# x's low halves subtracted by GpSimd, ctx's by VectorE and half of them in the step ahead; GpSimd in pieces of 512 columns

## The edit

The low halves of x are subtracted by GpSimd, in four places of its order, where VectorE did it; those of ctx stay with VectorE. Tiles 0 and 1 of ctx are split and turned in the step ahead (at the start, in `begin`), after the first half of that step's attention; tiles 2 and 3 stay at the start of their own step. GpSimd's `b_add` works on 512 columns at a time, and stands ahead of the last mask. The orders of TensorE, ScalarE and VectorE are changed with it in many places; the diff shows those at the start of a step and those on the halves.

```diff
 X_ORDER = [
     ("x1T", 0), ("x1T", 1), ("x1T", 2), ("x1T", 3), ("x2T", 0), ("x2T", 1), ("x2T", 2), ("x2T", 3), ("qk", 0),
-    ("qk", 1), ("qk", 2), ("qk", 3), ("qk", 4), ("qk", 5), ("qk", 6), ("qk", 7), ("qk", 8), ("qk", 9), ("qk", 10),
+    ("qk", 1), ("qk", 4), ("qk", 5), ("qk", 2), ("qk", 3), ("qk", 6), ("qk", 7), ("qk", 8), ("qk", 9), ("qk", 10),
...
-POOL_B_STEPS = PAIR
+POOL_B_STEPS = PAIR * HALVES
...
# SyncE
             def turn_ctx(q, t):
-                if t == 0 and (not isinstance(q, int) or q > 0):
-                    sp.wait_ge(att_full, q * GROUPS)
+                if t % HALVES == 0 and (not isinstance(q, int) or q > 0):
+                    sp.wait_ge(att_full, q * GROUPS - (GROUPS // 2 if t == 0 else 0))
...
             def step(q):
                 a, ahead, f = stages(q)
-                for t in range(TILES):
+                for t in range(HALVES, TILES):
                     turn_ctx(q, t)
...
                 if ahead and (not isinstance(q, int) or q < PAIRS - 3):
                     load_x_in(q + 3)
                 if a:
+                    for t in range(HALVES):
+                        turn_ctx(q + 1, t)
                     sp.wait_ge(att_full, q * GROUPS + GROUPS)
                     load_ctx(q + 1, 1)
...
                 load_x_in_when(2, 2 * CH)
+                for t in range(HALVES):
+                    turn_ctx(0, t)
...
# TensorE, start of the step
                     a_product(q + 1, 1, 1, 0, xb)
+                b_turn_x1(q, 0, xb)
+                b_turn_x1(q, 1, xb)
+                if a:
+                    a_product(q + 1, 1, 1, 1, xb)
                     a_product(q + 1, 1, 2, 0, xb)
-                b_turn_x1(q, 0, xb)
-                if a:
-                    a_product(q + 1, 1, 1, 1, xb)
+                    a_product(q + 1, 1, 1, 2, xb)
+                    a_product(q + 1, 1, 1, 3, xb)
                     a_product(q + 1, 1, 2, 1, xb)
-                    a_product(q + 1, 1, 1, 2, xb)
-                b_turn_x1(q, 1, xb)
-                if a:
-                    a_product(q + 1, 1, 2, 2, xb)
-                    a_product(q + 1, 1, 1, 3, xb)
-                    a_product(q + 1, 1, 2, 3, xb)
                     a_product(q + 1, 2, 0, 0, xb)
                     a_product(q + 1, 2, 0, 1, xb)
                     a_product(q + 1, 2, 0, 2, xb)
+                    a_product(q + 1, 2, 0, 3, xb)
+                    a_product(q + 1, 1, 2, 2, xb)
+                    a_product(q + 1, 1, 2, 3, xb)
                 b_turn_x1(q, 2, xb)
...
# ScalarE
+                b_half_ctx(0, 0)
+                b_half_ctx(0, 1)
 
             def step(q):
...
-                b_half_ctx(q, 0)
-                b_half_ctx(q, 1)
                 if a:
                     a_exp(q + 1, 1, 0)
...
+                if a:
+                    b_half_ctx(q + 1, 0)
                 if f:
                     f_rstd3(q - 1, steps_f)
...
+                if a:
+                    b_half_ctx(q + 1, 1)
+                if turn:
                     a_soft(q + 2, 0, 1)
...
# VectorE
-
-            def a_half_x(q, t):
-
-                dve.wait_ge(xhi_ready, q * TILES + (t + 1))
-                V.tensor_tensor(half_lo[:, t, :], x_in[:, t, :], half_hi[:, t, :], ALU.subtract).then_inc(xlo_ready, 1)
...
                 if f:
                     stats2_of(q - 1, 0, steps_f)
-                b_half_ctx(q, 0)
-                if f:
                     b_head_moments(q - 1, 1, 1)
-                b_half_ctx(q, 1)
-                if f:
                     b_head_stats(q - 1, 1, steps_f)
+                if a:
+                    a_gate(q + 1, 1, 0)
+                b_half_ctx(q, 2)
+                if f:
                     shift2_of(q - 1, 0)
-                b_half_ctx(q, 2)
+                    b_head_norm(q - 1, 1, steps_f)
                 b_half_ctx(q, 3)
-                if a:
-                    a_gate(q + 1, 1, 0)
                 b_split_lo(q, 0, xb, "x1T")
...
                 b_weights(q, 1, 4, xb)
-                b_weights(q, 1, 5, xb)
+                if a:
+                    b_half_ctx(q + 1, 0)
                 if f:
                     f_shift3(q - 1)
                 b_head_norm(q, 0, steps_b)
+                b_weights(q, 1, 5, xb)
                 if a:
                     a_norm(q + 1, 0, xb)
                     a_norm(q + 1, 1, xb)
                     a_norm(q + 1, 2, xb)
                     a_norm(q + 1, 3, xb)
                     a_mean(q + 1)
+                    b_half_ctx(q + 1, 1)
...
# GpSimd
+            def a_half_x(q, t):
+
+                pool.wait_ge(xhi_ready, q * TILES + (t + 1))
+                G.tensor_tensor(half_lo[:, t, :], x_in[:, t, :], half_hi[:, t, :], ALU.subtract).then_inc(xlo_ready, 1)
+
...
             def b_add(q, b):
 
-                steps = Steps(pool, pool_b, q * POOL_B_STEPS + b)
                 pool.wait_ge(hn_ready, q * PAIR + (b + 1))
-                steps.mark(G.tensor_tensor(hn[:, :, :], hn[:, :, :],
-                                           normw_bc[:, :, :].to_broadcast([P, HALVES, D]), ALU.mult))
-                steps.done()
-                to = x2[:, 2 * b:2 * b + 2, :]
-                was = x1[:, 0:2, :] if b == 0 else to
-                if b == 1:
-                    pool.wait_ge(x1_kept, q + 1)
-                G.tensor_tensor(to, hn[:, :, :], was, ALU.add).then_inc(y_ready, 1)
+                scaled = q * POOL_B_STEPS + HALVES * b
+                for j in range(HALVES):
+                    G.tensor_tensor(hn[:, j, :], hn[:, j, :], normw_bc[:, 0, :], ALU.mult).then_inc(pool_b, 1)
+                for j in range(HALVES):
+                    pool.wait_ge(pool_b, scaled + (j + 1))
+                    if j == 0 and b == 1:
+                        pool.wait_ge(x1_kept, q + 1)
+                    to = x2[:, 2 * b + j, :]
+                    was = x1[:, j, :] if b == 0 else to
+                    last = G.tensor_tensor(to, hn[:, j, :], was, ALU.add)
+                last.then_inc(y_ready, 1)
...
                 b_mask(q, 0, 0)
+                if turn:
+                    a_half_x(q + 2, 0)
+                b_mask(q, 0, 1)
                 if a:
                     a_diff(q + 1, 2)
-                b_mask(q, 0, 1)
                 b_mask(q, 0, 2)
                 b_keep_x1(q)
+                if turn:
+                    a_half_x(q + 2, 1)
                 b_mask(q, 0, 3)
+                if turn:
+                    a_half_x(q + 2, 2)
                 if a:
                     a_diff(q + 1, 3)
                 b_mask(q, 1, 0)
+                if turn:
+                    a_half_x(q + 2, 3)
                 b_mask(q, 1, 1)
                 b_mask(q, 1, 2)
+                b_add(q, 0)
                 b_mask(q, 1, 3)
-                b_add(q, 0)
```

More of the change, by code:

```diff
@@ L977, in step @@
                     prep_last(2)
+                if a:
+                    a_product(q + 1, 3, 1, 1, xb)
                 if f:
@@ L1000, in step @@
                 b_spread_max(q, 0, 2)
+                if f:
+                    f_last(q - 1, 1, 1, xb)
                 if a:
                     a_product(q + 1, 3, 2, 0, xb)
-                    a_product(q + 1, 3, 2, 1, xb)
                 if f:
-                    f_last(q - 1, 1, 1, xb)
                     f_last(q - 1, 1, 2, xb)
-                b_scores(q, 0, 1, xb)
+                b_scores(q, 0, 2, xb)
                 if f:
@@ L1010, in step @@
                 if a:
+                    a_product(q + 1, 3, 2, 1, xb)
+                b_spread_max(q, 0, 3)
+                if a:
                     a_product(q + 1, 3, 2, 2, xb)
-                b_spread_max(q, 0, 3)
-                b_scores(q, 0, 2, xb)
-                if a:
                     a_product(q + 1, 3, 2, 3, xb)
+                b_scores(q, 0, 1, xb)
                 b_values(q, 0, 0, xb)
@@ L1032, in step @@
                     f_last(q - 1, 2, 3, xb)
+                    f_last(q - 1, 3, 0, xb)
+                b_spread_max(q, 1, 2)
+                if f:
+                    f_last(q - 1, 3, 1, xb)
                 b_scores(q, 1, 1, xb)
                 if f:
-                    f_last(q - 1, 3, 0, xb)
-                    f_last(q - 1, 3, 1, xb)
-                b_spread_max(q, 1, 2)
+                    f_last(q - 1, 3, 2, xb)
+                b_spread_max(q, 1, 3)
+                if turn:
+                    a_product(q + 2, 0, 0, 0, xb)
                 if f:
-                    f_last(q - 1, 3, 2, xb)
                     f_last(q - 1, 3, 3, xb)
                 if turn:
-                    a_product(q + 2, 0, 0, 0, xb)
                     a_product(q + 2, 0, 0, 1, xb)
+                    a_product(q + 2, 0, 0, 2, xb)
+                b_scores(q, 1, 2, xb)
+                if turn:
+                    a_product(q + 2, 0, 0, 3, xb)
                     a_product(q + 2, 0, 2, 0, xb)
-                    a_product(q + 2, 0, 0, 2, xb)
-                b_spread_max(q, 1, 3)
```

(132 more changed lines are left out.)

105 lines of the change are left out of this document (34 added, 71 removed).

## What the kernel has to compute

```python
x = layernorm(x + recurrence(x))            # three 512x512 products, then a scan over the tokens
x = layernorm(x + xattn(x, ctx, ctx))       # 8 heads of 64, decay matrix D, causal
x = layernorm(x + x @ (W + lora).T + b)

# recurrence
f_pre, i_pre, h_pre = x @ W_f.T + b_f, x @ W_i.T + b_i, x @ W_h.T + b_h
diff = softplus(-f_pre) - softplus(-i_pre)
log_f, log_i = -softplus(diff), -softplus(-diff)
h[t] = exp(log_f[t]) * h[t-1] + exp(log_i[t]) * g(h_pre[t])      # written with logs and cumulative sums

# xattn
ig, fg = [q, k, v] @ igate_w.T + igate_b, [q, k, v] @ fgate_w.T + fgate_b
log_D = cumsum(log_sigmoid(fg))[s] - cumsum(log_sigmoid(fg))[t] + ig[t]    # -inf above the diagonal
C = (q @ k.T / 8) * exp(log_D - max(log_D))
h = (C / (max(|sum(C)|, exp(-max(log_D))) + 1e-6)) @ v                     # then a norm over each head
```

## The kernel as it stood

| | before |
|---|---|
| median of 3 runs | 1240.02 us (1238.94 to 1243.91) |
| the profiled execution's own time | 1241.16 us |
| its span in the trace | 1239.4 us |
| TensorE (PE) busy | 1158.2 us (93%) |
| VectorE (DVE) busy | 1062.4 us (86%) |
| ScalarE (ACT) busy | 1034.5 us (83%) |
| GpSimd (POOL) busy | 379.5 us (31%) |
| mean granted TensorE clock | 0.974 |

### Profiler output for the unedited kernel

How to read it: one execution, slowest core, us unless ns; L and a number is a source line. 1 busy time by engine, 2 the same in 40 slices (tenths; PEclk the granted TensorE clock), 3 DMA queues, 4 the chain that set the end, 5 groups by cost and what they waited for, 6 DMA issues and landing times.

```text
span 1239.4 us, 25469 instructions
## 1 busy us (share of the span) xinstructions
PE 1158.2 (93%) x7920; PEld 705.1 (57%) x7920; DVE 1062.4 (86%) x2865; ACT 1034.5 (83%) x2200; POOL 379.5 (31%) x434
## 2 busy tenths in 40 slices
PE   7989899999999999999999999999999999998585
PEld 4345556555665755565565655566565556656362
DVE  4667889899898989899898989989898999978664
ACT  5876798989989898998889898988989899886464
POOL 1132333234223323332333323332332332233130
PEclk9999999999999999999999999999999999997697
DMA  7240323433142343414133342314234341310301
GB/s 251 56 91 14 92 67 85 120 83 97 49 124 56 85 118 85 118 34 127 51 98 96 85 118 63 109 52 123 59 85 118 85 118 32 87 52 18 86 1 68
DMA packets 196066, 104.00 MB, mean 84 GB/s; under 512 B 136388, under 2 KB 169156, under 8 KB 196027
## 3 DMA queue, kind: packets, MB, share of 16 engines
q1 hardware_dynamic: 194442, 103.51, 31.1%
q10 hardware_dynamic: 1584, 0.01, 0.1%
HBM read 55.24 MB, written 16.78 MB: 58 GB/s over the span
## 4 chain that ended last, share of the span: by engine, by line
PE 41%; DVE 24%; SPq 10%; issue 10%; ACT 6%; DMA 3%; POOL 1%; DVEq 1%; ACTq 0%; POOLq 0%
SPq L439 10%; PE bank L652 5%; PE bank L654 5%; PE bank L653 5%; DVE x_res L1774 3%; PE bank L818 3%; PE bank L820 2%; PE bank L819 2%; DMA ctxT_lo<-half_lo 2%; PE bank L773 2%; PE bank L775 2%; PE bank L774 2%; DVE wts L1856 2%; PE bank L785 2%; DVE hn L1907 2%
## 5 line engine op out<-in xcount | busy, mean ns | idle before, releaser
L652 PE MATMUL bank<-xT_hi,w_hi 128*128 128x512 f16 x768 | 292.8, 381 | 10.6 <-DVE splus L1750 5.9
L654 PE MATMUL bank<-xT_hi,w_lo 128*128 128x512 f16 x768 | 291.9, 380 | 0.0
L653 PE MATMUL bank<-xT_lo,w_hi 128*128 128x512 f16 x768 | 291.7, 380 | 0.0
L2308 POOL TENSOR_SCALAR_AFFINE_SELECT dec<-dec 128x256 f32<-128x256 f32 x256 | 122.9, 503 | 460.4 <-ACT dec L1279 460.4
L1856 DVE SCALAR_TENSOR_TENSOR wts<-bank,dec 128x384 f32<-128x384 f32 x256 | 134.3, 547 | 34.7 <-PE bank L754 26.4
L1277 ACT ACTIVATE dec<-bank,a_tok 128x256 f32<-128x256 f32 x256 | 122.7, 479 | 22.1 <-PE bank L738 21.6
L2324 POOL TENSOR_TENSOR hn<-hn,normw_bc 128x1024 f32<-128x1024 f32 x31 | 73.9, 2384 | 218.6 <-DVE hn L1909 218.6
L652 PEld LDWEIGHTS bank<-xT_hi,w_hi 128*128 128x128 f16 x768 | 78.1, 102 | 91.3 <-DVE splus L1750 17.7
L1219 ACT ACTIVATE soft<-soft 128x512 f32<-128x512 f32 x192 | 120.6, 629 | 9.1 <-DVE soft L1729 4.9
L654 PEld LDWEIGHTS bank<-xT_hi,w_lo 128*128 128x128 f16 x768 | 75.1, 98 | 91.5 <-issue 1.1
L2297 POOL TENSOR_TENSOR fgate<-splus 128x512 f32<-128x512 f32 x64 | 81.8, 1277 | 141.9 <-DVE splus L1750 132.0
(11 more groups left out here) (188 smaller groups left out, 2755.8 us busy)
## 6 DMA issues: line engine op xcount, KB each, us to landing
x_in<-in_x_dram SPq DMA_DIRECT2D x16, 1024.0 KB, 6.8
x_res<-in_x_dram SPq DMA_DIRECT2D x16, 1024.0 KB, 5.2
ctx_v<-in_ctx_dram SPq DMA_DIRECT2D x64, 256.0 KB, 3.3
out_dram<-y SPq DMA_DIRECT2D x15, 1024.0 KB, 5.6
x<-in_L_attn_W_f_dram SPq DMA_DIRECT2D x1, 1024.0 KB, 6.0
y<-in_L_attn_W_i_dram SPq DMA_DIRECT2D x1, 1024.0 KB, 11.0
hid<-in_L_attn_W_h_dram SPq DMA_DIRECT2D x1, 1024.0 KB, 13.2
y<-in_L_ffn_W_dram SPq DMA_DIRECT2D x1, 1024.0 KB, 12.5
```

What stands on the lines that cost most here:

```text
L652: pe.matmul(to[:, :], hi, xT_hi[:, part, :], start=(part == 0), stop=False)
L653: pe.matmul(to[:, :], hi, xT_lo[:, part, :], start=False, stop=False)
L654: mm = pe.matmul(to[:, :], lo, xT_hi[:, part, :], start=False, stop=(part == CH - 1))
L2308: last = G.affine_select(out=diag, in_=diag, compare_op=ALU.is_ge, fill=0.0, base=0, pattern=[[0, 2], [1, P]], channel_multiplier=-1)
```

## On the chip

The kernel now needs 1.5% less time.

The changed kernel takes 1222.93 us (median of 4 runs, 1221.05 to 1225.4) against 1240.96 us before (4 runs): 18.0 us less, a ratio of 0.9854 with a 95% interval of 0.9826 to 0.9882. The profiled execution took 1223.19 us, its span is 1221.5 us, and the mean granted clock of TensorE is 0.974, as before.

The account below looks back on a forecast made before the run. The prediction held the kernel bound by TensorE where the change acts. It took a third to a half of 27 us of two waits, 9 to 12 us, and 1240 - 9 gave 1231 us, with a range of 1213 to 1248 us.

Parts of the forecast that it names:

- TensorE bounds the steady step: In a steady step of about 71 us TensorE is busy 69.5 us; only its idle time and small gaps can be won.
- the 1.4: In a steady step, the 1.4 us in which TensorE stands idle, which the prediction said can be won.
- half of the transposes leave the start of the step: On the DMA queue, half of ctx's eight transposes move a step ahead, and TensorE's 0.4 us wait for them goes.
- some 5 us: At the step's start on the DMA queue, the time that leaves this stretch with half of ctx's transposes moved ahead.
- The size, 9 us: Over the whole run, the gain taken from 1240 us to give 1231, the low end of 9 to 12 us.
- the share of the two waits: TensorE's waits for low halves of x1 and ctx, 16.7 and 10.1 us a run: a third to a half won.
- the rest move to other waits: What is not won of the 27 us reappears in other waits, since TensorE is full behind them.
- The work moved is not itself on the path: In a steady step, the four subtractions taken from VectorE, about 2.9 us, do not themselves set the time.
- The way to the slower side: x's low halves queue behind GpSimd's masks; transposes 2 us late cost 12 steps x 1.5 = 18 us, giving 1249; less likely.
- GpSimd at about 28 us a step: GpSimd's busy time rises from 23.3 us by four subtractions of x of 1.28 us each, 5.1 us.

## Looking back

### Why the prediction was right in its direction and too small

The kernel went from 1241.0 to 1222.9 us, where 1231 were forecast. The main cause: a start of the step in which TensorE no longer waits for the transposes of ctx, on a VectorE that has the time to keep up, in orders made for both. Over eleven steady steps TensorE's time without a matmul fell from 15.8 to 4.1 us. Without any one of the three most of the gain is gone. Starting from the changed kernel's 1222.9 us, with only the transposes of ctx's tiles 0 and 1 put back to the start of their step the kernel took 1239.0 us; with four instructions of 0.68 us each added in every step to VectorE, which nobody waits for, 1238.7 us; with both moves made in the old orders, and GpSimd's last products and sums in pieces of 1024 columns as before, 1335.2 us. Each by itself gives back 15.8 us or more of the 18.0.

- That TensorE bounds the steady step, and that only its idle time and small gaps can be won: right. A step went from 71.10 to 69.90 us, and about 0.4 us without a matmul are left of the 1.4. (The row that the 1.4 was read from gives 71.00 - 69.52 = 1.48; the mean of four steps is 1.4.)
- That half of the transposes leave the start of the step and that the wait for them goes: right. Putting back only these transposes costs 16.0 us, with 1.3 us a step in one row of TensorE's waits. But the stretch did not become "some 5 us" shorter: in one steady step of each kernel the last transpose was issued 12.2 us after the store of the results before and 10.3 after the change, 1.9 us sooner, since the queue then waits for VectorE's low halves of the other two tiles.
- The size, 9 us: half of the 18.0 measured. The term that was mis-sized is the share of the two waits, for the low halves of x1 and of ctx. The sum said a third to a half of 27 us, 9 to 12 (a half is 13.4), took the lowest value, and let the rest move to other waits. Measured, the two fell from 26.8 to 12.8 us over the whole run, by 14.0, though one wait of 8.3 us in the last step stayed, at 8.5. Hardly any of it moved elsewhere: the wait for the recurrence's products, whose banks VectorE empties into `splus`, which the sum did not hold, fell too, from 5.9 to 1.4 us, and in all TensorE's idle time in the span fell by 18.2 us.
- "The work moved is not itself on the path": this step failed. It was read off the busy shares, VectorE 65 of 71 us. Four instructions added to VectorE in the changed kernel, 2.7 us in a step, brought 1.02 us a step back, in waits for the decay matrix and for x1's low halves; and ahead of the steady steps the profiled execution lost 7.4 us more. In the changed kernel VectorE has 62.6 of 69.9 us. With x's low halves back on it the kernel took 1246.8 us, slower than before the change, although two tiles of ctx were still turned a step ahead; that in its turn was worth 9.3 us there, since without it, too, the kernel took 1256.1.
- What the prediction left out: the new orders. It priced the two moves as if they could stand alone. In the old orders x on GpSimd took 1251.6 us, as masks then come late and VectorE's weights wait 2 us a step for them, and TensorE 0.55 us a step for the weights; ctx a step ahead took 1309.3 us, both together 1335.2. The new orders without the moves, with GpSimd's smaller pieces, took 1256.1 us. That the forecast came out on the right side is in part luck: it rests on orders whose part it had not looked at.
- The way to the slower side, x's transposes late because their low halves queue on GpSimd: it did not happen. The queue waited for GpSimd's halves 5.4 us in 13 times over the whole run, 0.7 us at most, and no wait of TensorE for the turned x is among its larger ones in the steady steps. The risk on GpSimd was another one, masks behind subtractions, as the old order showed.
- GpSimd at about 28 us a step: 29.2. For x 5.1 us were forecast and 5.0 came, 1.25 us each; the pieces of 512 columns cost 1.38 and 1.32 us where half of the old whole was 1.19 and 1.20.

What stays open: which of the orders (TensorE's, ScalarE's, VectorE's) carries the moves; whether GpSimd's pieces of 512 columns win anything, which was not tried; whether other places for the two moves would have served in the old orders; and what part of the 8.1 us between the real subtractions on VectorE and the four idle instructions is more than their 3.3 against 2.7 us of work a step.

The Trainium skill, "GPSIMD Engine Reference", section "Performance versus the Vector engine", has GpSimd's elementwise addition of 2048 float32 columns 1.96 times as long as VectorE's. Here the same subtraction of 512 columns takes 1.25 us on GpSimd and 0.74 us on VectorE, 1.7 times.

### What to carry to other kernels

Where an engine is 98% busy in a steady step, read what ends its few waits there, and judge each long wait of the first and last steps by itself: one of 8.3 us stayed in full. An engine at 90% of the step is not free: before calling work on it off the path, add a few instructions that nobody waits for and see what they cost. In a kernel with fixed orders, a moved instruction and the order around it are one change: either half alone can be slower than neither.

### What the runs showed of the hardware

- Back to back on the queue, issuing a transpose of 128x512 in float16 within SBUF took 1.19 to 1.27 us; beside a 1 MB store and a load of ctx the first two took 1.95 and 2.26 us. From issue to landing it was 2.5 us.
- With x's subtractions moved to GpSimd and nothing else, VectorE's `neg_in`, which reads two operands in SBUF, went from 716 to 932 ns in the mean. One in each step is long: it took 1.70 us where a subtraction of x on GpSimd, of 1.16 us, had started 0.01 us before it, and the other three of the step took 0.67 to 0.69 us. The Trainium skill, "SBUF — State Buffer", section "SBUF: two separate sides", says that a VectorE operation with two SBUF inputs and a GpSimd operation that reads SBUF hold a shared port pair one at a time; the longer `neg_in` agrees with that.

```profile
L1760 DVE SCALAR_TENSOR_TENSOR neg_in<-fgate,cand 128x512 f32<-128x512 f32 x16 | 11.5, 716 | 0.0
```

```profile
L1755 DVE SCALAR_TENSOR_TENSOR neg_in<-fgate,cand 128x512 f32<-128x512 f32 x16 | 14.9, 932 | 0.0
```

```profile
545.53 1.16 POOL L2282 TENSOR_TENSOR half_lo<-x_in,half_hi 128x512 f16<-128x512 f32 x1
...
545.54 1.70 DVE L1755 SCALAR_TENSOR_TENSOR neg_in<-fgate,cand 128x512 f32<-128x512 f32 x1
```

The first row is the kernel before, the second the one with that move alone, both in 500 to 780 us: busy us, mean ns, idle before. The last two are from the timelines of the latter: start, us.

- VectorE's scans over two operands take 749 ns in the changed kernel and 708 before. That does not come from x's subtractions on GpSimd: with them back on VectorE it is 749 too, and with them on GpSimd in the old orders 699. It came with the new orders or with GpSimd's smaller pieces, which no run separates.
- More idle time of TensorE went with a lower clock. With ctx a step ahead in the old orders TensorE idled 38.7 us in eleven steps, and its granted clock was 0.95 in the mean; the same matmuls were busy 4.6% longer than before, where it idled 15.8 us at 1.00. From 620 to 630 us of that run it stood idle for 2.1 us of 10, and from 630 to 635 the granted clock was 0.50, the lower of its two levels (1.2 GHz). With 21.2 us of idle time in eleven steps, in the new orders without the moves, it still held at 1.00.
